# A pre-norm attention and expert layer on one core: v copied by ScalarE, tasks dealt anew over 64 slots, the end in half products

## The chip, the cores and the metric

The kernel runs on one core of a Trainium2 chip. The metric is the device time of one execution in microseconds (us), the median of three runs. A core has five engines that take their instructions in order and wait for one another by semaphores: TensorE (PE; its weight loads are shown as PEld), VectorE (DVE), ScalarE (ACT), GpSimd (POOL) and SyncE (SP), which here issues the transfers.

## The reference

The input x is 8 batches of 512 tokens of 128 numbers, float32. Cut to what matters:

```python
x = x + attn(layernorm(x))        # 16 heads of 8; q, k, v = tlin(.)
x = x + experts(layernorm(x))
# tlin(x, w, s, b) = x @ w.T * s + b
# attn: softmax(q @ k.T / sqrt(8)) @ v over 512 keys, then tlin with w_o
# experts: softmax over 10 gate logits, the best two, renormalised over the 8 true experts,
#          out = sum over e of weight_e * (x @ expert_w[e] + expert_b[e])
```

## The kernel before

**Tiles and slots.** The work runs in bodies of 64 slots, one body for each batch and a few ahead and behind (bodies -2 to 9; body b holds the exps of batch b). A slot has, on TensorE, one matmul of transposed scores (64 rows by 512, tile "st", L875) for ScalarE and one of plain scores (tile "s", L889) for VectorE, 31 slots further on (LEAD). ScalarE takes exp of the first into `probs` (L620). VectorE takes the negated maximum of each row of the second (L681). GpSimd splits these maxima into bfloat16 parts (`split0` to `split3`, L453 to L458), TensorE transposes them (`rows0` to `rows3`, L944), ScalarE copies them out and SyncE puts them into a spare row of q, so that exp sees scores less their maximum. Sixteen times a body a "beat" of four matmuls multiplies four tiles of `probs` by v with a column of ones (`values`, L907, `VALUES_AT`); the tile is `v_ones`, in which v's columns of 8 stand at a pitch of 41. After eight beats ScalarE copies the sums (`take_pv`, L578).

**Tasks.** Everything else is a task with a slot, a lag in bodies and a ring of banks (table `TASKS`): `xn_t` (transposed normalised x), `q`, `k`, `v` (projections), `ctx1` and `ctx0` (transposed context sums, divided by the ones' sum on VectorE, L699 and L701), `ctx_t`, `proj` (output projection and residual x1, L707), `xn2_t`, `logits`, and eight half-rows of experts, `e0a` to `e3b`: number t is a quarter of the batch's tokens, a and b are four experts each. TensorE does a slot's scores, then its beats, then its tasks. Ring A is three banks of accumulators emptied by ScalarE, ring D four emptied by VectorE; each holds score tiles and tasks in one order of places (`ring_places`), and the matmul of a place waits until the place three (or four) before it is emptied. ScalarE and VectorE meet their tiles in the same order.

**Around the change.** VectorE takes v with its scale and bias in one operation (L690), ScalarE copies ctx_t plainly (L582, which is the line of all its plain copies). VectorE has the gate of 17 small steps (L751 to L795), one in each of slots 33 to 49, and multiplies the "a" products by the gate's weights (L719). ScalarE copies the "b" products raw and GpSimd weighs them (L482); GpSimd sums eight experts in a `mix` (L489, L492, L494, L498), makes `x_bias` (L551), both normalisations (L463 to L470, L502 to L510) and the splits of q and k (L330 to L333, L540), in the order of `POOL_ORDER`. `prod` has two buffers, so the products of quarter t wait for the mix of quarter t - 2.

**The end.** Body 8 has no scores. There the last batch's context is projected, normalised and gated, quarters 2 and 3 of batch 6 are still mixed (`POOL_LAST`), and the last batch's experts follow: VectorE adds quarters 1 to 3 expert by expert (`last_sums`, L737, 24 operations), ScalarE copies e0a and e0b raw and GpSimd weighs and mixes them. Idle matmuls (`keep_warm`) stand where TensorE would pause: 10 behind the last expert product of batch 6, 2 behind xn2_t. The output of each batch leaves from one tile y.

## Time and profile before

| | |
|---|---|
| median of 3 runs | 483.72 us (483.21 to 484.44) |
| the profiled execution's own time | 483.1 us |
| its span, first to last instruction | 481.3 us |
| TensorE busy (granted clock 0.997) | 453.1 us, 94% |
| VectorE busy | 418.3 us, 87% |
| ScalarE busy | 330.4 us, 69% |
| GpSimd busy | 269.5 us, 56% |

The span is that of one profiled execution; its own time is 1.8 us more. Matmuls overlap in the records and their ends are modelled, so a share of 94% does not say that TensorE has only 6% to give. A time in square brackets in a row is the engine's idle time before the instruction, with what ended it; in rows grouped by line it stands behind the bar.

### The profile page before, as it was taken

The numbers are of one execution on the slowest core, as the hardware profiler recorded it, in microseconds if no ns is written. First come the engines' busy times: TensorE is split into PE (matmuls) and PEld (weight loads), VectorE is DVE, ScalarE is ACT, GpSimd is POOL, SyncE is SP. The second block draws the span as 40 slices with busy tenths as digits, with TensorE's granted clock in tenths as the row PEclk, the third lists the DMA queues.
The fourth block names the chain that finished last, engine by engine and source line by source line (L and its number), as shares of the span: only waits on it lengthen the run. The fifth ranks groups of instructions, "written<-read, shape, count | busy, mean of one in ns | idle before, by whom it ended". The sixth has DMA issues, their size and how long they took to land.

```text
span 481.3 us, 8625 instructions
## 1 busy us (share of the span) xinstructions
PE 453.1 (94%) x2884; PEld 151.8 (32%) x2886; DVE 418.3 (87%) x906; ACT 330.4 (69%) x635; POOL 269.5 (56%) x429
## 2 busy tenths in 40 slices
PE   6999999998999999999999999999999999999895
PEld 5433222332233322432233322332233322332241
DVE  6699899989989899989989899989988999974257
ACT  3127889787777868687777868687776777777400
POOL 7769362354463865557764765658753346152554
PEclk9999999999999999999999999999999999999998
DMA  7412000200021002200031002200021000000001
GB/s 253 148 35 80 24 3 29 96 19 3 12 93 38 1 3 82 81 3 1 25 100 41 3 1 67 96 3 3 23 90 50 3 3 23 3 1 25 0 2 44
DMA packets 19498, 19.40 MB, mean 40 GB/s; under 512 B 3831, under 2 KB 17021, under 8 KB 19454
## 3 DMA queue, kind: packets, MB, share of 16 engines
q1 hardware_dynamic: 18654, 18.19, 11.3%
q10 hardware_dynamic: 800, 0.66, 0.4%
q8 instruction: 23, 0.38, 0.4%
q14 instruction: 21, 0.17, 0.1%
HBM read 3.23 MB, written 2.10 MB: 11 GB/s over the span
## 4 chain that ended last, share of the span: by engine, by line
PE 69%; DVE 19%; ACT 6%; issue 3%; POOL 2%; POOLq 0%; DVEq 0%; ACTq 0%
PE pv_bank L907 22%; PE a_bank L875 15%; DVE neg_max L681 13%; PE d_bank L986 7%; PE d_bank L889 6%; ACT probs L620 4%; PE a_bank L986 3%; PE a_bank L953 3%; PE d_bank L957 2%; PE d_bank L982 2%; PE d_bank L973 2%; PE pv_bank L862 1%; PE d_bank L963 1%; ACT xn_t L582 1%; PE a_bank L967 1%
## 5 line engine op out<-in xcount | busy, mean ns | idle before, releaser
L681 DVE TENSOR_REDUCE neg_max<-d_bank 128x1 f32<-128x512 f32 x512 | 322.8, 679 | 23.8 <-PE d_bank L889 22.5
L620 ACT ACTIVATE probs<-a_bank 128x512 f32<-128x512 f32 x512 | 273.8, 596 | 66.6 <-PE a_bank L875 65.5
L875 PE MATMUL a_bank<-q_rows,k_rows 64*128 64x512 bf16 x512 | 157.3, 382 | 9.9 <-ACT probs L620 3.2
L889 PE MATMUL d_bank<-k_rows,q_rows 64*128 64x512 bf16 x512 | 162.1, 382 | 3.7 <-DVE neg_max L681 3.0
L907 PE MATMUL pv_bank<-probs,v_ones 128*32 128x512 f32 x1024 | 136.4, 604 | 0.8 <-ACT probs L620 0.7
L875 PEld LDWEIGHTS a_bank<-q_rows,k_rows 64*128 64x128 bf16 x512 | 36.5, 93 | 158.0 <-ACT probs L620 111.2
L453 POOL TENSOR_TENSOR max_parts<-neg_max,zeros 128x16 bf16<-128x16 f32 x32 | 7.0, 220 | 93.3 <-DVE neg_max L681 93.3
L489 POOL TENSOR_TENSOR sum<-prod 128x512 f32<-128x512 f32 x29 | 36.8, 1271 | 22.2 <-DVE prod L719 19.8
L889 PEld LDWEIGHTS d_bank<-k_rows,q_rows 64*128 64x128 bf16 x512 | 37.4, 93 | 23.5 <-DVE neg_max L681 21.1
L986 PE MATMUL d_bank<-w_exp,xn_t 128*128 128x512 f32 x78 | 43.0, 639 | 0.0
L719 DVE TENSOR_TENSOR prod<-d_bank,combine_w 128x512 f32<-128x512 f32 x35 | 23.9, 684 | 14.8 <-PE d_bank L986 14.4
L482 POOL TENSOR_TENSOR prod<-prod,combine_w 128x512 f32<-128x512 f32 (+1 forms) x22 | 23.7, 1078 | 21.6 <-DVE prod L719 17.2
L582 ACT COPY prod<-a_bank 128x512 f32<-128x512 f32 x23 | 13.5, 585 | 30.3 <-PE a_bank L986 30.3
L907 PEld LDWEIGHTS pv_bank<-probs,v_ones 128*32 128x32 f32 x1024 | 20.2, 108 | 41.9 <-issue 35.6
L582 ACT COPY xn_t<-a_bank 128x512 f32<-128x512 f32 x16 | 9.4, 589 | 26.2 <-PE a_bank L948 17.9
L986 PE MATMUL a_bank<-w_exp,xn_t 128*128 128x512 f32 x50 | 25.5, 594 | 0.0
L540 POOL CAST qk_parts<-qk_full 128x512 bf16<-128x512 f32 x14 | 8.5, 609 | 28.3 <-ACT qk_full L606 28.3
L492 POOL TENSOR_TENSOR sum<-sum 128x256 f32<-128x256 f32 x29 | 21.0, 725 | 2.3
L582 ACT COPY max_rows<-a_bank 16x512 bf16<-16x512 bf16 x32 | 17.9, 559 | 1.8 <-PE a_bank L944 1.8
L330 POOL TENSOR_TENSOR qk_parts<-qk_full,qk_parts 128x512 bf16<-128x512 f32 x15 | 17.4, 1157 | 2.6 <-ACT qk_full L606 1.4
L333 POOL TENSOR_TENSOR qk_parts<-qk_rest,qk_parts 128x512 bf16<-128x512 f32 x15 | 17.4, 1157 | 1.2
L331 POOL TENSOR_TENSOR qk_rest<-qk_full,qk_parts 128x512 f32<-128x512 f32 x15 | 17.3, 1156 | 0.0
(127 smaller groups left out, 475.8 us busy)
## 6 DMA issues: line engine op xcount, KB each, us to landing
q_rows<-qk_parts SPq DMA_DIRECT2D x96, 64.0 KB, 2.1
k_rows<-qk_parts SPq DMA_DIRECT2D x86, 64.0 KB, 2.1
x_all<-x SPq DMA_DIRECT2D x8, 256.0 KB, 6.3
layer_out<-y SPq DMA_DIRECT2D x8, 256.0 KB, 2.0
k_rows<-qk_parts ACTq DMA_DIRECT2D x10, 64.0 KB, 2.3
w_exp<-experts SPq DMA_DIRECT2D x1, 512.0 KB
q_rows<-max_rows SPq DMA_DIRECT2D x32, 16.0 KB
q_rows<-zero_rows SPq DMA_DIRECT2D x6, 64.0 KB
```

What stands on the lines that cost most here:

```text
L330: eng.tensor_tensor(qk_parts[:, n, 1, :], full, qk_parts[:, n, 0, :], ALU.subtract).then_inc(qk_split[n], 1)
L482: pool.tensor_tensor(prod[:, t % 2, raw, :], prod[:, t % 2, raw, :], combine_w[:, b % 2, t, raw].unsqueeze(2).to_broadcast(four), ALU.mult ...
L489: pool.tensor_tensor(sum4[:, :, :], prod[:, t % 2, 0:4, :], prod[:, t % 2, 4:8, :], ALU.add)\
L492: pool.tensor_tensor(sum2[:, :, :], sum4[:, 0:2, :], sum4[:, 2:4, :], ALU.add).then_inc(mixed, 1)
L582: act.copy(to, of).then_inc(a_done, 1)
L620: act.activation(probs[:, a % NPROBS, :], a_tile("st", a)[:, :], ACT.Exp).then_inc(a_done, 1)
L681: V.reduce_max(neg_max[:, n % 2, t, c:c + 1], d_tile("s", u)[:, :], AX_X, negate=True)\
L719: V.tensor_tensor(prod_of(dve, b, name), bank[:, :].rearrange("p (e d) -> p e d", e=4), combine_w[:, b % 2, t, 4 * half:4 * half + 4].unsq ...
L875: T_.matmul(a_tile("st", a)[:, :], k_rows[b % 2][strip, pair, keys], q_rows[b % 2][strip, pair, :], start=True, stop=True).then_inc(a_fill ...
L889: T_.matmul(d_tile("s", u)[:, :], q_rows[b % 2][strip, pair, queries], k_rows[b % 2][strip, pair, :], start=True, stop=True).then_inc(d_fi ...
L907: last = T_.matmul(pv_bank[32 * c:32 * c + 32, :], v_ones[b % 2][:, at:at + 32], probs[:, (SLOTS * b + 4 * beat + c) % NPROBS, :], start=b ...
L986: last = T_.matmul(bank[:, :], xn2_t[:, b % 2, P * t:P * t + P], w_exp[:, 512 * half:512 * half + 512], start=False, stop=True)
```

## The change

It does six things.

1. v goes to ring A, slot 11: ScalarE copies it without scale and bias. As the weights of a softmax sum to one, scale and bias act the same on the normalised sums, and they go into ScalarE's copy of ctx_t (features are on partitions there, so both are one number for a partition). The vectors transferred at the start lose v's bias.
2. Tasks move: e1 from slot 4 to 0, ctx1 to 5, xn_t to 21, ctx0 to 44, e0 from 51 (ahead of rows0) to 54 (behind it); two beats move, 38 to 39 and 45 to 43; the statistics of x from slots 10 and 11 to 8 and 9; the gate's exp from 36 to 38.
3. GpSimd does mix1 behind the normalisation, not ahead of x_bias.
4. In bodies 7 and 8: e1 of batch 6 from slot 61 to 63, e2 and e3 earlier, and e2a, e2b and e3a each in two products of 256 columns, the first some slots ahead. Six idle matmuls, not ten.
5. mix3 of batch 6 waits on GpSimd until the last gate is complete; ScalarE weighs e0a and e0b of the last batch, four operations of 128x128 each, when the gate is complete, in place of two raw copies and GpSimd's product.
6. The last batch has an output tile of its own, `y_last`, and the 24 sums another order: quarter 3's last four experts stand at the end.

The helpers `a_taken`, `d_taken`, `a_made`, `d_made`, `a_tile` and `d_tile` become `taken`, `made` and `tile_of`, which look up the ring.

```diff
-WARM_FIRST, WARM_LAST, WARM_COPY = 40, 10, 2
+WARM_FIRST, WARM_LAST, WARM_COPY = 40, 6, 2
...
 TASKS = (
-    (4, "e1a", -2, "D"), (4, "e1b", -2, "A"), (4, "ctx1", -1, "D"), (6, "rows1", 0, "A"), (11, "ctx_t", -1, "A"),
-    (13, "v", 1, "D"), (15, "e2a", -2, "D"), (15, "e2b", -2, "A"), (17, "proj", -1, "D"), (20, "xn_t", 2, "A"),
+    (0, "e1a", -2, "D"), (0, "e1b", -2, "A"), (5, "ctx1", -1, "D"), (6, "rows1", 0, "A"), (11, "ctx_t", -1, "A"),
+    (11, "v", 1, "A"), (15, "e2a", -2, "D"), (15, "e2b", -2, "A"), (17, "proj", -1, "D"), (21, "xn_t", 2, "A"),
     (21, "rows2", 0, "A"), (28, "xn2_t", -1, "A"), (28, "q", 2, "A"), (28, "k", 2, "A"), (30, "logits", -1, "D"),
-    (37, "e3a", -2, "D"), (37, "e3b", -2, "A"), (40, "rows3", 0, "A"), (43, "ctx0", 0, "D"), (51, "e0a", -1, "D"),
-    (51, "e0b", -1, "A"), (53, "rows0", 1, "A"),
+    (37, "e3a", -2, "D"), (37, "e3b", -2, "A"), (40, "rows3", 0, "A"), (44, "ctx0", 0, "D"), (53, "rows0", 1, "A"),
+    (54, "e0a", -1, "D"), (54, "e0b", -1, "A"),
 )
...
-FIRST_BODY = {"xn_t": 41, "q": 45, "k": 48, "rows0": 53}
-
-SOON = {"e0a": 53, "e0b": 53, "e1a": 61, "e1b": 61}
-LAST_BODY = {"e2a": 9, "e2b": 13, "e3a": 22, "e3b": 26}
+COPIED = ("rows0", "rows1", "rows2", "rows3", "xn_t", "xn2_t", "v")
+
+FIRST_BODY = {"xn_t": 41, "q": 46, "k": 48, "rows0": 53}
+
+SOON = {"e0a": 53, "e0b": 53, "e1a": 63, "e1b": 63}
+LAST_BODY = {"e2a": 2, "e2b": 9, "e3a": 20, "e3b": 22}
+
+FIRST_HALF = {"e2a": -1, "e2b": 3, "e3a": 13}
 
 LAST_BATCH = ("e1a", "e2a", "e3a", "e0a", "e0b", "e1b", "e2b", "e3b")
 
 EARLY_BIASES = ("e0a", "e0b", "e1a")
 BIAS_BESIDE = {"e2a": "e1b", "e3a": "e2b"}
-LAST_AT = 35
-
-
-VALUES_AT = (8, 11, 13, 20, 23, 26, 32, 35, 38, 45, 47, 50, 56, 59, 62, 66)
+LAST_AT = 45
+
+
+VALUES_AT = (8, 11, 13, 20, 23, 26, 32, 35, 39, 43, 47, 50, 56, 59, 62, 66)
 PV_AT = {1: 2, 0: 35}
-STATS_AT, AGGR_AT = 10, 11
+STATS_AT, AGGR_AT = 8, 9
 STATS2_AT, AGGR2_AT, CENTRE2_AT = 18, 19, 20
-GATE_AT, GATE_EXP_AT = 33, 36
-POOL_ORDER = ("split1", "biases", "mix1", "x_bias", "norm", "split2", "norm2", "ksplit", "split3", "mix2", "qsplit",
+GATE_AT, GATE_EXP_AT = 33, 38
+POOL_ORDER = ("split1", "biases", "x_bias", "norm", "mix1", "split2", "norm2", "ksplit", "split3", "mix2", "qsplit",
               "split0", "mix3", "mix0")
 POOL_LATE = ("split1", "x_bias", "mix1", "split2", "norm2", "split3", "mix2", "mix3", "mix0", "late1")
 POOL_LAST = ("x_bias", "late2", "norm2", "late3", "mix0")
...
-V_BV, V_BO, V_BG, V_SCALES, V_END = 0, 4 * P, 5 * P, 5 * P + TOPW, 5 * P + TOPW + 4
...
+V_BO, V_BG, V_SCALES, V_END = 0, P, P + TOPW, P + TOPW + 4
...
+            if b < 1 and name in ("xn_t", "q", "k") or b == B - 1 and name in ("ctx_t", "xn2_t"):
+                return "A"
...
+            if name == "v":
+                return v_columns(b % 2)[:, :, 0:HD], bank[:, :].rearrange("p (n d) -> p n d", d=HD)
+            return xn_t[:, :], bank[:, :]
+
+        def y_of(b):
+            return y_last if b == B - 1 else y
 
...
-                if (f"e{t}b", b) in a_at:
+                if (f"e{t}b", b) in a_at and b < B - 1:
...
-                if t == 0:
+                if t == 0 and b < B - 1:
                     wait(pool, y_free, 16 * b)
-                pool.tensor_tensor(y[:, t, :], sum1[:, :], x1[:, b % 2, t, :], ALU.add).then_inc(mixed, 1)
+                pool.tensor_tensor(y_of(b)[:, t, :], sum1[:, :], x1[:, b % 2, t, :], ALU.add).then_inc(mixed, 1)
...
                     if name.startswith("late"):
+                        if name == "late3":
+
+                            pool.wait_ge(gate, GATE_STEPS * B)
                         mix(B - 2, int(name[-1]))
...
+                bank = tile_of(name, b)
+                if name in COPIED:
+                    if name.startswith("rows"):
+                        wait(act, rows_max, 16 * (4 * b + int(name[-1]) - 1))
+                    if name == "v" and b < 2:
+                        act.wait_ge(v_ones_set[b], 2)
+                    to, of = copy_of(b, name)
+                    made(act, name, b)
+                    act.copy(to, of).then_inc(a_done, 1)
                 elif name == "ctx_t":
-                    take(b, name, ctx_t[:, :], bank[:, :])
-                elif name == "xn2_t":
-                    take(b, name, xn2_t[:, b % 2, :], bank[:, :])
+
+                    made(act, name, b)
+                    act.activation(ctx_t[:, :], bank[:, :], ACT.Identity, scale=scales[:, 2:3],
+                                   bias=qkv_bias_nat[:, 2:3]).then_inc(a_done, 1)
...
+                elif b == B - 1:
+                    t, half = e_of(name)
+                    weighed = prod_of(act, b, name)
+                    made(act, name, b)
+                    act.wait_ge(gate, GATE_STEPS * B)
+                    for e in range(4):
+                        last = act.activation(weighed[:, e, :], bank[:, P * e:P * e + P], ACT.Identity,
+                                              scale=combine_w[:, b % 2, t, 4 * half + e:4 * half + e + 1])
+                    last.then_inc(a_done, 1)
                 else:
-                    take(b, name, prod_of(act, b, name).rearrange("p e d -> p (e d)"), bank[:, :])
+                    raw = prod_of(act, b, name)
+                    made(act, name, b)
+                    act.copy(raw.rearrange("p e d -> p (e d)"), bank[:, :]).then_inc(a_done, 1)
...
-                if name == "v":
-                    if b < 2:
+                bank = tile_of(name, b)
+                made(dve, name, b)
+                if name in COPIED:
+                    if name.startswith("rows"):
+                        wait(dve, rows_max, 16 * (4 * b + int(name[-1]) - 1))
+                    if name == "v" and b < 2:
                         dve.wait_ge(v_ones_set[b], 2)
-                    V.scalar_tensor_tensor(
-                        out=v_columns(b % 2)[:, :, 0:HD],
-                        in0=bank[:, :].rearrange("p (n d) -> p n d", d=HD), scalar=scales[:, 2:3],
-                        in1=b_v_all.rearrange("p (n d) -> p n d", d=HD),
-                        op0=ALU.mult, op1=ALU.add).then_inc(d_done, 1)
+                    to, of = copy_of(b, name)
+                    V.tensor_copy(to, of).then_inc(d_done, 1)
...
                 b = B - 1
-                dve.wait_ge(y_free, 16 * b)
                 dve.wait_ge(gate, GATE_STEPS * B)
-                for e in range(NE):
-                    for t in range(1, QT):
-                        name = f"e{t}{'ab'[e // 4]}"
-                        if e % 4 == 0 and (name, b) in a_at:
-                            a_made(dve, name, b)
-                        elif e % 4 == 0:
-                            d_made(dve, name, b)
-                        if e > 0:
-                            dve.wait_ge(last_mixed[t], e)
-                        V.scalar_tensor_tensor(
-                            out=y[:, t, :], in0=e_tile(name, b)[:, P * (e % 4):P * (e % 4) + P],
-                            scalar=combine_w[:, b % 2, t, e:e + 1],
-                            in1=y[:, t, :] if e else x1[:, b % 2, t, :], op0=ALU.mult, op1=ALU.add)\
-                            .then_inc(last_mixed[t], 1)
+
+                order_of = [(e, t) for e in range(4) for t in (1, 2, 3)] + \
+                           [(e, t) for e in range(4, NE) for t in (1, 2)] + [(e, 3) for e in range(4, NE)]
+                for e, t in order_of:
+                    name = f"e{t}{'ab'[e // 4]}"
+                    if e % 4 == 0:
+                        made(dve, name, b)
+                    if e > 0:
+                        dve.wait_ge(last_mixed[t], e)
+                    V.scalar_tensor_tensor(
+                        out=y_last[:, t, :], in0=tile_of(name, b)[:, P * (e % 4):P * (e % 4) + P],
+                        scalar=combine_w[:, b % 2, t, e:e + 1],
+                        in1=y_last[:, t, :] if e else x1[:, b % 2, t, :], op0=ALU.mult, op1=ALU.add)\
+                        .then_inc(last_mixed[t], 1)
...
+            def expert_half(b, name, part):
+
+                bank, filled = bank_free(b, name)
+                if part == 0:
+                    expert_biases(b, name)
+                t, half = e_of(name)
+                cols = slice(2 * P * part, 2 * P * part + 2 * P)
+                last = T_.matmul(bank[:, cols], xn2_t[:, b % 2, P * t:P * t + P],
+                                 w_exp[:, 512 * half + cols.start:512 * half + cols.stop], start=False, stop=part == 1)
+                if part == 1:
+                    last.then_inc(filled, 1)
+
             def task(b, name):
+                if b == B - 2 and name in FIRST_HALF:
+                    expert_half(b, name, 1)
+                    return
...
+                    for name, at in FIRST_HALF.items():
+                        if (body, s) == (B - (at < 0), at % SLOTS):
+                            expert_half(B - 2, name, 0)
...
-        "vectors": np.concatenate([np.tile(a["attn_b_v"][v_order], 4), a["attn_b_o"], a["ffn_gate_b"]] + scalars),
-        "qk_biases": np.stack([a["attn_b_q"][qk_order], a["attn_b_k"][qk_order]], axis=1),
+        "vectors": np.concatenate([a["attn_b_o"], a["ffn_gate_b"]] + scalars),
+        "qkv_biases": np.stack([a["attn_b_q"][qk_order], a["attn_b_k"][qk_order], a["attn_b_v"][v_order]], axis=1),
```

## Rows read from the trace of the kernel before

**Rows 1.** Windows: length, then busy us (instructions) of PE, PEld, DVE, ACT, POOL

```profile
185.21:239.86 54.65, 52.67 (x344) 17.20 (x344) 50.09 (x109) 41.45 (x81) 34.75 (x53) 1.00 0.11 37
...
451.93:481.30 29.37, 21.77 (x83) 9.16 (x84) 17.26 (x59) 3.76 (x7) 15.67 (x20) 0.95 0.05 19
```

**Rows 2.** VectorE by line, 185.21 to 239.86 us: busy us, mean ns | idle before

```profile
L690 DVE SCALAR_TENSOR_TENSOR v_ones<-d_bank,vec_all 128x512 f32<-128x512 f32 x1 | 0.8, 752 | 0.5 <-PE d_bank L957 0.5
L707 DVE SCALAR_TENSOR_TENSOR x<-d_bank,vec_all,x_bias 128x512 f32<-128x512 f32 x1 | 0.8, 751 | 0.0
L773 DVE SCALAR_TENSOR_TENSOR g<-g,order 128x40 f32<-128x40 f32 x1 | 0.7, 717 | 0.0
```

**Rows 3.** ScalarE by line, same stretch

```profile
L606 ACT ACTIVATE qk_full<-a_bank,qk_bias,qk_scale 128x512 f32<-128x512 f32 x2 | 1.6, 777 | 0.3 <-PE a_bank L953 0.3
...
L582 ACT COPY ctx_t<-a_bank 128x512 f32<-128x512 f32 x1 | 0.6, 587 | 0.4 <-PE a_bank L967 0.4
L628 ACT ACTIVATE g<-g 128x40 f32<-128x40 f32 x1 | 0.2, 238 | 0.0
```

**Rows 4.** Chain of waits, same body: start us, us, what

```profile
215.16 0.18 DVE neg_max L681
...
228.14 0.39 PE d_bank L889
```

**Rows 5.** Timeline of TensorE, four places of that body: start us, us, instruction

```profile
204.58 0.39 PE L944 MATMUL a_bank<-identity_bf,max_parts 128*16 128x128 bf16 x4
205.01 0.39 PE L875 MATMUL a_bank<-q_rows,k_rows 64*128 64x512 bf16 x1
...
205.83 0.64 PE L907 MATMUL pv_bank<-probs,v_ones 128*32 128x512 f32 x4
...
225.71 0.39 PE L875 MATMUL a_bank<-q_rows,k_rows 64*128 64x512 bf16 x1
...
226.25 1.06 PE L907 MATMUL pv_bank<-probs,v_ones 128*32 128x512 f32 x8
...
231.91 0.39 PE L875 MATMUL a_bank<-q_rows,k_rows 64*128 64x512 bf16 x1
...
234.45 0.64 PE L907 MATMUL pv_bank<-probs,v_ones 128*32 128x512 f32 x4
...
238.95 0.39 PE L875 MATMUL a_bank<-q_rows,k_rows 64*128 64x512 bf16 x1
...
240.34 0.64 PE L907 MATMUL pv_bank<-probs,v_ones 128*32 128x512 f32 x4
```

**Rows 6.** Timeline of VectorE behind v in body 0

```profile
47.27 4.27 DVE L681 TENSOR_REDUCE neg_max<-d_bank 128x1 f32<-128x512 f32 x7
```

**Rows 7.** Timeline of GpSimd in the body of rows 1

```profile
190.23 1.04 POOL L482 TENSOR_TENSOR prod<-prod,combine_w 128x512 f32<-128x512 f32 x1 [3.02 <-DVE prod L719]
...
194.46 1.29 POOL L551 TENSOR_TENSOR x_bias<-x_all,vec_all 128x512 f32<-128x512 f32 x1
...
201.53 0.22 POOL L453 TENSOR_TENSOR max_parts<-neg_max,zeros 128x16 bf16<-128x16 f32 x1 [2.08 <-DVE neg_max L681]
...
230.37 0.22 POOL L458 TENSOR_TENSOR max_parts<-neg_rest,max_parts 128x16 bf16<-128x16 f32 x1
```

**Rows 8.** Timeline of GpSimd and VectorE in the end

```profile
459.22 1.27 POOL L489 TENSOR_TENSOR sum<-prod 128x512 f32<-128x512 f32 x1 [3.62 <-DVE prod L719]
...
462.79 0.20 POOL L556 TENSOR_TENSOR var_eps<-mean_var,eps 128x4 f32<-128x4 f32 x1
...
473.75 1.90 POOL L482 TENSOR_TENSOR prod<-prod,combine_w 128x1024 f32<-128x1024 f32 x1 [4.22 <-ACT prod L582]
...
460.88 0.38 DVE L836 BATCH_NORM_AGGREGATE mean_var<-stats 128x2 f32<-128x6 f32 x4
```

**Rows 9.** Timeline of VectorE, gate steps of the last batch

```profile
468.01 0.50 DVE L756 TENSOR_TENSOR g<-logits,g 128x40 f32<-128x40 f32 x1
...
470.32 0.20 DVE L773 SCALAR_TENSOR_TENSOR g<-g,order 128x40 f32<-128x40 f32 x1
```

More of the change, by code:

```diff
@@ L235, in build @@
         y = sb("y", [P, QT, P])
+        y_last = sb("y_last", [P, QT, P])
         w_loaded = sem("w_loaded")
@@ L364, in put_max_rows @@
             def put_max_rows(b, g):
-                a_taken(sync, f"rows{g}", b)
+                taken(sync, f"rows{g}", b)
                 sync.dma_start(q_rows[b % 2][MAX_ROW::MAX_STEP, 2 * g:2 * g + 2, :], max_rows[:, g % 2, :])\
@@ L449, in part @@
                     return max_parts[:, r, :, :].rearrange("p t (h k c) -> p t h k c", h=2, k=4)[:, :, :, k, :]
-                d_taken(pool, "s", 16 * n + 15)
+                taken(pool, "s", 16 * n + 15)
                 if n >= 2:
-                    a_made(pool, f"rows{(g + 2) % 4}", b - (g < 2))
+                    made(pool, f"rows{(g + 2) % 4}", b - (g < 2))
                 pool.tensor_tensor(part(0), whole, zeros[:, :, :, :], ALU.add).then_inc(max_split, 1)
@@ L808, in _ @@
             aggregate(1)
-            a_taken(dve, "k", 0)
-            split_qk(dve, 0, 1, a_tile("k", 0)[:, :], d_bank[ND - 1])
+            taken(dve, "k", 0)
+            split_qk(dve, 0, 1, tile_of("k", 0)[:, :], d_bank[ND - 1])
             for body in BODIES:
@@ L826, in _ @@
                         if s == STATS2_AT:
-                            d_taken(dve, "proj", b)
+                            taken(dve, "proj", b)
                             for t in range(QT):
@@ L898, in values @@
                 g, t = beat // 4, beat % 4
-                a_taken(pe, "st", SLOTS * b + 4 * beat + 3)
+                taken(pe, "st", SLOTS * b + 4 * beat + 3)
                 if beat == 0:
-                    d_taken(pe, "v", b)
+                    taken(pe, "v", b)
                 if beat % 8 == 0:
@@ L951, in task @@
                         pe.wait_ge(w_loaded, W_DMAS * 16)
-                    a_taken(pe, "xn_t", b)
+                    taken(pe, "xn_t", b)
                     last = T_.matmul(bank[:, :], w_qk_t[:, "qk".index(name), :], xn_t[:, :], start=True, stop=True)
                 elif name == "v":
-                    a_taken(pe, "xn_t", b)
+                    taken(pe, "xn_t", b)
                     for t in range(QT):
@@ L964, in task @@
                 elif name == "ctx_t":
-                    d_taken(pe, "ctx1", b)
+                    taken(pe, "ctx1", b)
                     for t in range(QT):
@@ L970, in task @@
                 elif name == "proj":
-                    a_taken(pe, "ctx_t", b)
+                    taken(pe, "ctx_t", b)
                     for t in range(QT):
@@ L979, in task @@
                 elif name == "logits":
-                    a_taken(pe, "xn2_t", b)
+                    taken(pe, "xn2_t", b)
                     for t in range(QT):
```

103 lines of the change are left out of this document (47 added, 56 removed).

## The prediction

> **What bounds the kernel now.** I read the windows first, body by body [rows 1]. Bodies 2 to 5, four alike to 0.01 us, take 54.65 us each, and in the one shown TensorE shows 52.67 us busy, VectorE 50.09, ScalarE 41.45, GpSimd 34.75. No engine has a comfortable lead: TensorE and VectorE are both within 10% of the body. So a cut in one engine's work pays only in the stretch where that engine is the late one, and the chain of waits says which stretch this is [rows 4]. From slot 33, where the gate steps begin, to slot 49 it runs on VectorE, from 215.16 to 228.14 us: 13.0 us. In the other 41.7 us of the body it runs on TensorE with short detours.
>
> Next, TensorE's own price of a slot. Two slots (four score matmuls) between 225.71 and the beat at 226.25 take 0.54 us [rows 5], so a slot is 0.23 and a change to another kind of matmul 0.08. Against that, in the same group:
> - Slots 22 and 23 behind rows2's transposes (204.58 to 205.01, 0.43): the next beat comes at 205.83, after 0.82 us; own work is 2 x 0.23 + 0.08 = 0.54. About 0.3 us is lost: ScalarE has a copy and three exps to do.
> - Slots 52 to 56 with rows0 behind e0: 231.91 to 234.45 = 2.54 us, own work 5 x 0.23 + 0.43 + 0.24 = 1.8. About 0.75 lost: ScalarE has the e0b copy, rows0 and five exps, TensorE has nothing long.
> - Slots 63, 0, 1 and 2: 238.95 to 240.34 = 1.39, own work 4 x 0.23 + 0.08 = 1.0. 0.4 lost, the last held by an exp.
>
> Last, the end [rows 1, 8]: 29.37 us from the last exp on, a single chain with little beside it.
>
> **v to ScalarE.** VectorE loses one instruction of 0.75 us a body [rows 2], at slot 13. In the steady body VectorE had waited 0.5 us just before it (idle column): it lies in the stretch bound by TensorE, whose matmuls for v stay. Worth nothing there. In body 0 it is different: behind v seven maxima run back to back, 4.27 us or 0.61 each [rows 6], so VectorE is late there and the time saved counts once: 0.75 less its overlap with the next, -0.6.
> What ScalarE gains in work: a copy of 128x512. Nearest row: a copy from a bank at 587 ns [rows 3]. The strided destination is not in the trace for ScalarE. On VectorE it costs nothing visible: 0.752 strided, against 0.751 for the contiguous form of the same operation (L707) [rows 2]. Below: 0.5 us, its overlap with the next taken off. Above: twice the copy, 1.2. I take 0.6. What hides it: the 1.09 us of v's matmuls and the beat of slot 13 behind them. Behind the copy on its queue stand exp 12 to 14 and behind these beat 3 at slot 20, seven slots later. Body 0 and 1 also wait for the zeroed v tile, long set. The A banks are three: ctx_t and v fill two of them, the slot behind needs the third, whose exp is done. At 1.2 us the cover is just used up; above 1.5 each further 0.1 costs 0.1 a body.
>
> **Scale and bias on ctx_t.** The copy of 587 becomes the form with scale and bias that q and k have, 777 ns [rows 3]: +0.19 a body, hidden behind v's matmuls in the steady bodies, bare once, in the end. The Trainium skill, ScalarE: Activation LUTs, What ACT_TABLE_LOAD costs, gives about 93 ns for each per-partition operand; two of them make 0.19, and the trace agrees (777 against 587).
>
> **The tasks dealt around it.** These pay by filling the three losses above.
> - e1 from slot 4 to slot 0: two pairs of products, some 2 us on TensorE, stand between slots 0 and 1. ScalarE catches up there, and the 0.4 us goes. What is thinner is slots 3 to 8: six exps, rows1 and ctx_raw on ScalarE, 6 x 0.5 + 0.5 + 0.6 = 4.1 us, against 6 x 0.23 + two transposes of 0.5 = 2.6 on TensorE. The three A banks let TensorE run up to 1.5 us ahead, which is what it needs. Gain 0.3 to 0.4; worst, the loss moves from slot 1 to slot 7, gain 0.
> - xn_t from 20 to 21, beside rows2: a transpose of 0.6 us more between exps. Gain 0.3.
> - e0 behind rows0 (54), not ahead of it: 0.75 lost goes, but rows0 now comes 2 us sooner and needs the maxima of slot 48 split by GpSimd. GpSimd ends that split at 230.59 [rows 7], 2.45 us after the release at 228.14 [rows 4]; TensorE needs 0.3 for a slot, 1.0 for the beat and 0.8 for three slots, 2.1. A wait of some 0.4 is new (bounds 0 and 0.75, the whole loss). Gain 0.35.
> - beats 38 to 39 and 45 to 43, ctx0 43 to 44, gate exp 36 to 38: all inside the stretch bound by VectorE, whose instructions don't change: 0.
> - statistics from 10 to 8: same instructions. Worth 0 by itself; but mix1 now stands behind the normalisation on GpSimd. Before, mix1 runs from 190.23 until x_bias starts at 194.46, 4.2 us, and split2 at 201.53 comes after 2.08 us of idle [rows 7]. The normalisation keeps its end, so mix1 behind it eats the idle 2.1 us and delays split2 by up to 2.1, less what its earlier statistics give back (up to 1): to about 203. Rows2 was due at 204.58 [rows 5] and is due some 0.7 sooner with the gains above; split2 takes about 1. I charge 0.25 a body for that.
> Sum, bodies 2 to 6: 0.35 + 0.3 + 0.35 - 0.25 = 0.75 to 1.0; I take 0.9, x 5 = 4.5. Body 1 has no e1 at its head and no mix1: 0.65. Body 7 has no rows0: 0.65. The head stays: TensorE works off its warming matmuls, and v's copy, behind ScalarE's DMA issues of the k rows, is wanted only by the first beat. The smaller vectors transfer is off its path too.
>
> **The end.** Before, mix2 of batch 6 runs from 459.22 for 3.6 us. So var_eps starts at 462.79 though mean_var was ready at 461.26, and xn2 waits for it: 1.5 us [rows 8]. Now e2a's first half stands in the shadow of the last exp (body 7's last beat waited for it) and its other half and e2b's first beside ctx_raw's copy. mix2 starts some 2.4 us sooner and is over by 460.3. I reckon 0.5 for the last beat, 0.2 for projection's other neighbours, 1.35 for var_eps no longer late (what is late next is mean_var itself), less 0.19 for ctx_t: -1.9. Six warming matmuls in place of ten only end before xn2 arrives. In the gate the step at 468.01 took 0.50 us beside GpSimd's mix3, and one like it (a second is as long) where the one at 470.32 took 0.20 [rows 9]; the new wait puts mix3 behind the gate: -0.5. Behind that wait stand mix3, mix0 and SyncE's last two outputs. mix3 (3.6 us) now comes after the gate, ahead of mix0, and ScalarE's eight weighings replace GpSimd's product of 1.90 us [rows 8]. Their size, 128x128, is in no row: between 0.24 (128x40) and 0.78 (128x512 with scale and bias) [rows 3]; nearer the small one, 0.34, so 2.7 us, hidden behind mix3; at 0.78 mix0 would start 2.6 late. GpSimd after the gate: two mixes of at most 3.6, where it had some 1.4 us of waiting for the copies, 1.90 and one mix: +0.3, beside VectorE's sums. VectorE's 24 sums keep their number, but the last four now follow one another: +0.45. Net of the end: -1.9 - 0.5 + 0.45 = -2.0.
>
> Sum: 0.6 + 0.65 + 4.5 + 0.65 + 2.0 = 8.4 us off the profiled execution's 483.1 us (span 481.3 and 1.8 around it): 474.7. The three timed runs have a median of 483.72, 0.6 higher: **475.3 us**.
>
> **The rivals.**
> 1. *VectorE's stretch takes it back.* Whatever is won before slot 33 is only held in the banks, and the steady bodies keep their 54.65; the end and body 0 remain: 2.0 + 0.6, so 481.1. For it: VectorE's 50.09 of 54.65. Against: its maxima had idle time ahead of slot 33. 13%.
> 2. *GpSimd's new order is late.* split2 behind mix1 holds rows2 by 1 us a body where I charge 0.25: 5 x 0.75 = 3.8 less, 479. For it: it is due within half a microsecond. 12%.
> 3. *The gate steps collide with GpSimd: slower.* In the 13 us stretch the step of L773 took 717 ns, and 0.20 us in the end, where GpSimd was idle [rows 2, 9]; one more step is as long. All else moves by about 1 us against GpSimd's row of splits and mixes, so which step is held is drawn anew. Each held step costs 0.5 us, as the difference of the two says, on the path. Two more a body use up the gain; four more make 2.1 - 0.9 = +1.2 a body, x 7, less the end: about 489. For it: about half of the 17 steps read two tiles of SBUF and GpSimd is busy almost throughout. Against: both sides hang on the same release (the k copy and slot 32), so the phase should move little. 10%. The Trainium skill, SBUF — State Buffer, Who interferes with whom, says that a VectorE instruction with two SBUF inputs and a GpSimd instruction that reads SBUF exclude one another for a whole instruction; by that rule any of these steps may be held, and the trace agrees for L773, 717 ns against 200.
> 4. *The order does more:* the 13 us stretch shrinks too, as fewer steps are held: 1 us a body, 469. 8%.
>
> **How the numbers follow.** Forecast 57% (472 to 479). What a measurement here can tell from no change is 0.3%, 1.5 us. Faster: 57 + 12 + 8 and half of rival 1 and a little more, 0.84; within: 0.06; slower: 0.10. The range takes in v's copy at twice the cost, the weighings at 0.78 and rival 2, and part of 1 and 4: 470.5 to 482.
>
> **What would show it.** Right: bodies 2 to 5 near 53.7 us, VectorE busy 0.7 less in each; slots 63 to 2, 21 to 23 and 53 to 56 at their own pitch; the VectorE stretch still 13 us; var_eps right behind mean_var in the end. Wrong: a body at 54.6 with more idle VectorE (rival 1), rows2's transposes held by GpSimd's split2 (2), gate steps over 0.5 us in number (3).

## The result, and the profile after

| | before | after |
|---|---|---|
| median of 12 runs each, side by side | 484.49 us (483.21 to 484.89) | 481.46 us (481.3 to 483.3) |
| profiled execution, its own time | 483.1 | 481.5 |
| its span | 481.3 | 479.7 |

The ratio is 0.9957, interval 0.9947 to 0.9968: 0.43% faster, 3.0 us. The forecast was 8.4 us, so the sign was right and the size was not; 481.46 lies inside the stated range of 470.5 to 482 only because its slow edge made room for the rivals. The two profiled executions stand only 1.6 us apart; the rest of the 3.0 is in the runs of before of that comparison, of which most lay in the upper of its two groups of times (about 483.5 and 484.7, with granted clocks of 0.997 and 0.994).

The first reading is again by stage. From the first exp of each body to that of the next, in both traces (us); body 7 goes to the start of the last exp, where the end begins:

| | head | body 0 | 1 | 2 | 3 | 4 | 5 | 6 | 7 | end |
|---|---|---|---|---|---|---|---|---|---|---|
| before | 33.91 | 46.37 | 50.28 | 54.66 | 54.65 | 54.65 | 54.65 | 52.02 | 50.74 | 29.36 |
| after | 34.17 | 45.89 | 49.41 | 54.86 | 55.95 | 54.73 | 54.74 | 51.54 | 47.55 | 30.83 |
| forecast of the difference | 0 | -0.6 | -0.65 | -0.9 | -0.9 | -0.9 | -0.9 | -0.9 | -0.65 | -2.0 |
| measured | +0.26 | -0.48 | -0.87 | +0.20 | +1.30 | +0.08 | +0.09 | -0.48 | \*\* | -1.72 \*\* |

\*\* Body 7 and the end together, forecast -2.65: work moved from the one into the other. Bodies 0 and 1 behaved about as forecast, body 6 gave half and body 7 with the end two thirds. The head's 0.26 is this execution's own: two kernels below with the same head took 33.92 and 33.94. The four steady bodies, 2 to 5, should have given 3.6 us and took 1.7.

Windows of after (length, then busy us and instructions of TensorE, its loads, VectorE, ScalarE, GpSimd, then granted clock, DMA share, GB/s). First body 5, body 3 and the end, then four short stretches inside body 3:

```profile
295.01:349.75 54.74, 53.00 (x345) 17.38 (x346) 50.27 (x108) 42.30 (x82) 34.72 (x53) 1.00 0.11 37
184.34:240.28 55.94, 54.05 (x345) 17.14 (x346) 50.39 (x108) 42.28 (x82) 34.74 (x53) 0.97 0.11 36
448.84:479.70 30.86, 23.85 (x91) 10.06 (x91) 18.09 (x61) 4.96 (x14) 14.56 (x19) 0.99 0.05 18
225.00:226.00 1.00, 0.60 (x5) 0.25 (x9) 0.97 (x4) 0.00 (x0) 0.00 (x0) 1.00 0.00 0
226.00:228.00 2.00, 2.00 (x14) 0.29 (x6) 2.00 (x7) 0.21 (x1) 0.00 (x0) 0.55 0.00 0
228.00:230.00 2.00, 2.00 (x12) 0.20 (x8) 2.00 (x7) 1.37 (x3) 0.94 (x5) 0.59 0.00 0
230.00:232.00 2.00, 1.65 (x17) 0.53 (x13) 1.68 (x4) 1.53 (x4) 1.92 (x2) 1.00 0.00 0
```

Against [rows 1]: ScalarE's 41.45 us became 42.30, as v's copy (0.63) and the form with scale and bias (+0.19) say. VectorE's 50.09 became 50.27, although it lost an instruction of 0.75 us. So others of its instructions have grown by about 0.9 us. Body 3 is 1.2 us longer than body 5 for a reason of its own: for part of it the granted clock was near 0.5 of full speed, the 1.2 GHz level.

VectorE by line and form in body 5 (busy us, mean ns, idle before) shows what has grown:

```profile
L799 DVE TENSOR_TENSOR g<-g 128x40 f32<-128x40 f32 x1 | 1.1, 1126 | 0.0
...
L785 DVE TENSOR_TENSOR g<-g 128x40 f32<-128x40 f32 x1 | 0.8, 780 | 0.0
...
L794 DVE SCALAR_TENSOR_TENSOR g<-g,order 128x40 f32<-128x40 f32 x1 | 0.7, 719 | 0.0
...
L792 DVE TENSOR_TENSOR g<-g 128x40 f32<-128x40 f32 x1 | 0.4, 394 | 0.0
```

L794 is the step that [rows 2] had as L773, with 717 ns, and is unchanged. L799 was L778 and took 407 ns in the trace of before: 0.72 of the 0.9 is here, the rest is spread in small parts over the others. The timeline of VectorE around it, and that of GpSimd (start us, us, instruction), body 5 of after:

```profile
333.70 0.68 DVE L699 TENSOR_REDUCE neg_max<-d_bank 128x1 f32<-128x512 f32 x1
334.29 1.13 DVE L799 TENSOR_TENSOR g<-g 128x40 f32<-128x40 f32 x1
335.34 0.68 DVE L699 TENSOR_REDUCE neg_max<-d_bank 128x1 f32<-128x512 f32 x1
335.94 0.34 DVE L721 RECIPROCAL inv_sum<-d_bank 128x32 f32<-128x32 f32 x1
336.32 0.42 DVE L723 TENSOR_TENSOR ctx_tok<-d_bank,inv_sum 128x256 f32<-128x256 f32 x1
```

```profile
332.98 1.16 POOL L336 TENSOR_TENSOR qk_rest<-qk_full,qk_parts 128x512 f32<-128x512 f32 x1
334.21 1.16 POOL L338 TENSOR_TENSOR qk_parts<-qk_rest,qk_parts 128x512 bf16<-128x512 f32 x1
```

The gate step starts 0.08 us after GpSimd's subtraction began and ends when that ends. The maxima around it, which read a bank, take 0.68 us all through, also beside GpSimd's instructions. What was ahead of that step before, ctx0's reciprocal and product (0.34 and 0.42 us), is now behind it: that is the change of ctx0 from slot 43 to slot 44. TensorE pays for it, timeline of body 5:

```profile
334.65 0.38 PE L896 MATMUL a_bank<-q_rows,k_rows 64*128 64x512 bf16 x1
...
336.08 0.39 PE L910 MATMUL d_bank<-k_rows,q_rows 64*128 64x512 bf16 x1 [1.05 <-DVE neg_max L699]
...
340.79 0.38 PE L980 MATMUL a_bank<-identity_bf,max_parts 128*16 128x128 bf16 x4 [0.18 <-POOL max_parts L463]
```

Before, the one idle time in that place was 0.51 us:

```profile
224.40 0.39 PE L889 MATMUL d_bank<-k_rows,q_rows 64*128 64x512 bf16 x1 [0.51 <-DVE neg_max L681]
```

The idle time of 0.25 us behind slot 1, a part of the late slot that [rows 5] show, is gone. The 0.18 is the new wait of rows0 for GpSimd's split; it stands in the place of one of 0.19 for ScalarE's copy. In the chain of waits (start us, us, what) the stretch held by VectorE is now

```profile
324.47 0.19 DVE neg_max L699
...
334.37 1.05 DVE g L799
...
339.51 0.07 issue
```

15.0 us, where [rows 4] had 13.0, and it now leaves VectorE through GpSimd's split for rows0, no longer straight to a score matmul.

In slots of a steady body (exp start, us from the body's first exp): slot 24 came at 22.04 before and at 21.55 after, slot 33 at 29.84 and 29.36, slot 44 at 38.50 and 38.16, slot 57 at 50.66 and 50.75. So half a microsecond is won ahead of the gate, 0.34 of it is still there at slot 44, and all of it is gone at slot 57.

### The profile page after: what moved, and what is told of

Same layout as the page of the kernel before. It is cut to its first block, busy times and chain, and to the rows that moved or that the text cites. A ratio compares the mean times of both kernels' runs of the same rounds, so it can differ in the third digit from the quotient of the medians.

```text
span 479.7 us, 8641 instructions
## 1 busy us (share of the span) xinstructions
PE 454.3 (95%) x2888; PEld 153.4 (32%) x2888; DVE 416.2 (87%) x898; ACT 338.1 (70%) x649; POOL 267.7 (56%) x428
## 4 chain that ended last, share of the span: by engine, by line
PE 50%; DVE 17%; ACT 4%; issue 3%; POOL 1%; POOLq 0%; DVEq 0%
PE pv_bank L928 16%; PE a_bank L896 11%; DVE neg_max L699 9%; PE d_bank L1022 6%; PE d_bank L910 4%; ACT probs L638 4%; PE a_bank L1022 3%; PE d_bank L1009 2%; PE a_bank L989 2%; PE d_bank L1018 1%; DVE y_last L758 1%; PE d_bank L948 1%; DVE g L799 1%; PE a_bank L993 1%; PE a_bank L1003 1%
## 5 line engine op out<-in xcount | busy, mean ns | idle before, releaser
L910 PEld LDWEIGHTS d_bank<-k_rows,q_rows 64*128 64x128 bf16 x512 | 37.5, 93 | 27.8 <-DVE neg_max L699 25.5
L1022 PE MATMUL d_bank<-w_exp,xn_t 128*128 128x512 f32 x72 | 39.6, 638 | 0.0
L627 ACT COPY prod<-a_bank 128x512 f32<-128x512 f32 x21 | 12.3, 586 | 28.1 <-PE a_bank L1022 26.2
L1022 PE MATMUL a_bank<-w_exp,xn_t 128*128 128x512 f32 x50 | 25.5, 594 | 0.0
L487 POOL TENSOR_TENSOR prod<-prod,combine_w 128x512 f32<-128x512 f32 x21 | 21.9, 1042 | 5.3 <-DVE prod L741 5.0
L468 POOL TENSOR_TENSOR var_eps<-mean_var,eps 128x4 f32<-128x4 f32 x7 | 1.4, 202 | 31.5 <-DVE mean_var L678 31.5
```

Of the source, the lines that this page charges most:

```text
L487: pool.tensor_tensor(prod[:, t % 2, raw, :], prod[:, t % 2, raw, :], combine_w[:, b % 2, t, raw].unsqueeze(2).to_broadcast(four), ALU.mult ...
L910: T_.matmul(tile_of("s", u)[:, :], q_rows[b % 2][strip, pair, queries], k_rows[b % 2][strip, pair, :], start=True, stop=True).then_inc(d_f ...
L1022: last = T_.matmul(bank[:, :], xn2_t[:, b % 2, P * t:P * t + P], w_exp[:, 512 * half:512 * half + 512], start=False, stop=True)
```

## The experiments

The theory: the forecast gains of the steady body are there, and one gate step held by a GpSimd instruction, through ctx0's slot, takes them back (the mechanism of my rival 3, in one step). Rival: what is won ahead of slot 33 is always lost in VectorE's stretch, whatever stands in it (rival 1). Each kernel below is the changed kernel with one edit, unless it says *before*. Ratios are to the kernel before, run beside it on the same chip. The profiled pieces are compared by stage, since a stretch at the lower clock, about 3.4 us long, comes in the head, a body or the end of some executions and makes that stage longer: by 0.9 us in one kernel's body 1, by 1.2 to 1.3 in a steady body or the end, by 2.0 to 2.1 in the head.

### ctx0 back to slot 43

```diff
-    (44, "ctx0", 0, "D")
+    (43, "ctx0", 0, "D")
```

> The changed kernel with ctx0 back from slot 44 to 43, nothing else. Theory: in the stretch bound by VectorE (slots 33 to 49) the gate step L799 took 1130 ns where its like takes 200 to 400, held by the last subtraction of GpSimd's qsplit, because ctx0's reciprocal and product (0.75 us) no longer stand ahead of it. With ctx0 back the step takes 0.4 us, the stretch 14.9 us and not 15.6, a steady body 54.0 and not 54.7, and TensorE is no longer idle for over 1 us there, so the granted clock stays up in all bodies (1.2 us in body 3): 477.5 to 478.5 us. Rival, VectorE's own work bounds the body whatever the phase: 481.4 within 0.5. Rival, the stall merely moves to rows0: 481.

480.07 us, ratio 0.9928 (0.9907 to 0.9949). Windows, a steady body, and its gate step:

```profile
238.42:292.44 54.02, 53.11 (x345) 17.27 (x346) 49.55 (x108) 42.18 (x82) 34.71 (x53) 1.00 0.11 37
```

```profile
L799 DVE TENSOR_TENSOR g<-g 128x40 f32<-128x40 f32 x1 | 0.4, 406 | 0.0
```

The step fell from 1126 to 406 ns, VectorE's busy time by 0.72 us and the body by 0.72 us (54.74 to 54.02). With the step free, the body is 0.63 below before: the gain was not lost for want of room in VectorE's stretch, so rival 1 falls. In body 0 and body 7 slot 43 is the worse one, by 0.28 and 0.55. The total missed the 477.5 to 478.5 expected: the clock stayed up in the steady bodies, but the end had a stretch at the lower one and took 32.11 us instead of 30.83, and the head took 34.74 instead of 34.17.

### Before, with ctx0 at slot 44 alone

```diff
-    (43, "ctx0", 0, "D")
+    (44, "ctx0", 0, "D")
```

> The kernel before with one edit of the change alone: ctx0 from slot 43 to 44. Theory: the gate step L778 then starts 0.7 us sooner, just behind the start of GpSimd's subtraction L333, is held for all of it and takes 1.13 us, not 0.41; the four steady bodies take 55.4 us, not 54.65, and TensorE idles over a microsecond there, which may bring a drop of the granted clock: 486.5 to 488 us. Rival, ctx0's slot is worth nothing by itself: 483.6.

487.17 us, ratio 1.0079 (1.0053 to 1.0105): slower, by one number in a table. Window of a steady body, then the gate step and GpSimd's subtraction from the timelines of body 3:

```profile
241.69:297.06 55.37, 53.22 (x344) 17.30 (x344) 50.82 (x109) 41.46 (x82) 34.75 (x53) 1.00 0.11 37
```

```profile
226.06 1.12 DVE L778 TENSOR_TENSOR g<-g 128x40 f32<-128x40 f32 x1
```

```profile
225.97 1.16 POOL L333 TENSOR_TENSOR qk_parts<-qk_rest,qk_parts 128x512 bf16<-128x512 f32 x1
```

The held step is the same, 1123 ns where it had 407, and the body the same 0.72 longer (55.37 against 54.65). The cause of the longer body is shown from both sides: taken out of the new kernel and put into the old one. Here slot 44 costs in body 0 and body 7 too, 0.27 and 0.43. TensorE's idle time over a microsecond did not come: it was 0.24 and 0.43 us, so the 1.05 us of the changed kernel needs more than the held step.

### GpSimd's mix2 ahead of ksplit, in both kernels

```diff
-POOL_ORDER = (... "norm2", "ksplit", "split3", "mix2", "qsplit",
+POOL_ORDER = (... "norm2", "mix2", "ksplit", "split3", "qsplit",
```

This changes no instruction, only what GpSimd does while VectorE runs its 17 gate steps. In the new kernel:

> The changed kernel with GpSimd's mix2 ahead of ksplit instead of behind split3, where GpSimd has been idle for 4 us, so that qsplit ends 4 us sooner and GpSimd is idle from slot 40 to 48. Theory: gate steps held by GpSimd are what lengthens VectorE's stretch: L794 and L799 (0.72 and 1.13 us) go back to 0.2 each, L785 may stay held; the stretch shrinks by 1.3 us or more, body 53.3 to 53.5, and no clock loss: 474 us. Rival, VectorE's maxima alone bound the stretch or TensorE takes over at once: 479 or more.

473.48 us, ratio 0.9791 (0.9760 to 0.9821). In the kernel before:

> The kernel before with the same move of mix2 ahead of ksplit, nothing else. Theory of the held gate steps: L773 (0.72) and L771 and L778 go back to 0.2, L764 may stay held by qsplit; 0.8 us a body, six bodies: 479.5 us. Rival, held steps are not on the path: 484.3.

480.23 us, ratio 0.9922 (0.9901 to 0.9943). Window of a steady body of the first, then its gate steps in body 3:

```profile
235.42:288.46 53.04, 52.45 (x345) 17.30 (x346) 48.58 (x108) 42.30 (x83) 34.67 (x53) 1.00 0.12 38
```

```profile
216.97 0.60 DVE L787 SCALAR_TENSOR_TENSOR g<-g 128x40 f32<-128x40 f32 x1
...
219.50 0.18 DVE L794 SCALAR_TENSOR_TENSOR g<-g,order 128x40 f32<-128x40 f32 x1
...
220.90 0.18 DVE L799 TENSOR_TENSOR g<-g 128x40 f32<-128x40 f32 x1
```

L794 took 719 and now 183 ns, L799 1126 and now 181, L785 780 and now 220, L792 394 and now 182; only L777 (548) and L787 (602) are held, where they took 316 and 284. The body is 53.04, 1.70 shorter than the changed kernel's 54.74; VectorE's busy time is 1.69 less. In the old kernel the same move took bodies 2 to 5 from 54.65 to 53.73. The changed kernel with mix2 early is the fastest here, 2.1% faster than before. Between the two kernels with mix2 early a steady body differs by 0.69 (53.73 less 53.04): what v and the dealt tasks win is kept through VectorE's stretch here too, now with ctx0 at slot 44.

### v back to VectorE

```diff
-    (11, "v", 1, "A")
+    (13, "v", 1, "D")
```

VectorE then copies it plainly; scale and bias stay on ctx_t.

> The changed kernel with v copied by VectorE on ring D at slot 13, as before the change (a plain copy, scale and bias still on ctx_t). Theory: v lies in the stretch that TensorE bounds, so its place is worth nothing in the steady bodies; body 0 gets 0.5 us longer: 481.9 us. Rival, VectorE bounds the body on the whole and v's 0.66 us counts in each of eight: 486. Rival, ScalarE's copy and the fuller ring A cost something at slot 11: under 481.

483.93 us, ratio 0.9988 (0.9969 to 1.0007).

```profile
242.11:297.04 54.93, 53.19 (x345) 17.38 (x346) 50.70 (x109) 41.67 (x81) 34.69 (x53) 1.00 0.11 37
```

Body 0 is 0.54 longer than in the changed kernel, body 1 0.45 and each of the bodies 2 to 6 about 0.20. So v's move, with ring and slot, is worth 2.0 us, not the 0.6 of body 0 alone. ScalarE's copy into the strided tile took 0.62 to 0.63 us, and the forecast's 0.6 was right.

### The tasks one at a time

e1 and ctx1 back to slot 4; e0 back to slot 51, ahead of rows0; GpSimd's mix1 back ahead of x_bias, with the statistics at slots 10 and 11:

```diff
-    (0, "e1a", -2, "D"), (0, "e1b", -2, "A"), (5, "ctx1", -1, "D")
+    (4, "e1a", -2, "D"), (4, "e1b", -2, "A"), (4, "ctx1", -1, "D")
```

> The changed kernel with e1 and ctx1 back at slot 4 (from 0 and 5). Theory read from the trace of the change: the loss ahead of the last beat only moved from slots 63 to 2 into slots 5 to 8, where ScalarE's exps hold TensorE for 0.55 us; undone, a steady body differs by 0.1 us at most, 481 to 482.3 us. Rival, the term of the prediction: e1 at slot 0 gains 0.35 us in each of six bodies, undone 483.5.

```diff
-    (53, "rows0", 1, "A"), (54, "e0a", -1, "D"), (54, "e0b", -1, "A")
+    (51, "e0a", -1, "D"), (51, "e0b", -1, "A"), (53, "rows0", 1, "A")
```

> The changed kernel with e0 back at slot 51, ahead of rows0. Theory from the trace of the change: rows0 waits for split0 (TensorE stands 0.3 us) and the stretch from the beat of slot 50 to that of 56 is 4.8 us, where it was 5.0 before; undone a body is 0.2 us longer, 54.9 us. Rival, the term of the prediction, 0.35 a body: 55.1.

```diff
-STATS_AT, AGGR_AT = 8, 9
+STATS_AT, AGGR_AT = 10, 11
-POOL_ORDER = ("split1", "biases", "x_bias", "norm", "mix1", "split2",
+POOL_ORDER = ("split1", "biases", "mix1", "x_bias", "norm", "split2",
```

> The changed kernel with GpSimd's mix1 ahead of x_bias and the statistics at slots 10 and 11, as before. Theory: in the trace of the change split2 ends 0.7 us before rows2 wants it, so the new order holds nobody and undoing it changes no body: 54.73 us. Rival, the charge of the prediction, 0.25 a body: 54.5.

Medians 483.97 (0.9981, 0.9963 to 0.9999), 482.25 (0.9969, 0.9953 to 0.9984) and 481.19 us (0.9945, 0.9925 to 0.9965). The steady body of each, one fence for each kernel in this order:

```profile
242.36:297.20 54.84, 52.84 (x344) 17.44 (x344) 50.17 (x108) 42.47 (x82) 34.67 (x53) 1.00 0.11 37
```

```profile
240.58:295.48 54.90, 52.92 (x345) 17.23 (x346) 50.36 (x108) 42.25 (x82) 34.66 (x53) 1.00 0.11 37
```

```profile
240.01:294.73 54.72, 52.98 (x345) 17.37 (x346) 50.28 (x108) 42.27 (x82) 34.73 (x53) 1.00 0.11 37
```

Against the changed kernel's 54.74: e1's place is worth 0.11 a body, e0's 0.16 and GpSimd's order nothing. The first median is 2.5 us above the changed kernel's and 0.11 a body doesn't explain it; its two executions with the highest granted clock, 0.997, took 481.55, so the stage lengths are the better measure. With v's 0.20 the three make 0.47 of the 0.63 us that a body gains once no more steps are held; the remaining 0.16 lies between slots 20 and 24 (the changed kernel is 0.31 us ahead of before at slot 20 and 0.49 at slot 24), where xn_t was moved, and was not run alone.

### The end: its tasks, and the wait of mix3

First the end's tasks, halves and ten idle matmuls (`WARM_LAST`) as before; then the new kernel without the wait that puts mix3 behind the gate:

```diff
-SOON = {"e0a": 53, "e0b": 53, "e1a": 63, "e1b": 63}
-LAST_BODY = {"e2a": 2, "e2b": 9, "e3a": 20, "e3b": 22}
-FIRST_HALF = {"e2a": -1, "e2b": 3, "e3a": 13}
+SOON = {"e0a": 53, "e0b": 53, "e1a": 61, "e1b": 61}
+LAST_BODY = {"e2a": 9, "e2b": 13, "e3a": 22, "e3b": 26}
+FIRST_HALF = {}
```

> The changed kernel with the tasks of bodies 7 and 8 as before: e1 of batch 6 at slot 61, e2 and e3 at 9, 13, 22 and 26 in whole products, ten idle matmuls. The wait of mix3, ScalarE's weighings and the order of the sums stay. Theory: the new places win 0.6 us up to the last beat and 0.9 ahead of xn2 (GpSimd's mix2 out of the way) and lose 0.3 at ctx1, 1.2 in all: 482.7 us; with ten idle matmuls a drop of the granted clock in the end is less likely. Rival, the halves are worth nothing: 481.5.

```diff
-            if name == "late3":
-                pool.wait_ge(gate, GATE_STEPS * B)
```

> The changed kernel without the wait that puts mix3 of batch 6 behind the last gate on GpSimd, nothing else (no data needs it). Theory: two gate steps are held by mix3 again, the gate takes 4.5 us and not 3.8, the 24 sums on VectorE still end last: +0.7, 482.2 us. Rival, GpSimd with two mixes behind the gate sets the end, and the wait costs: under 481.

482.82 us (0.9980, 0.9962 to 0.9997) and 481.79 us (0.9970, 0.9952 to 0.9988). By stage, body 7 and the end took 79.24 us with the old tasks against the changed kernel's 78.38, 0.86 more, where 1.2 was expected. Without the wait they took 78.92, 0.54 more, and the last batch's gate 4.60 us against 4.07: close to the 0.5 forecast.

### Ten idle matmuls again, and the two slots joined

Both start from the kernel with mix2 early.

```diff
-WARM_FIRST, WARM_LAST, WARM_COPY = 40, 6, 2
+WARM_FIRST, WARM_LAST, WARM_COPY = 40, 10, 2
```

> The changed kernel with mix2 ahead of ksplit (as in a_mix2_early) and ten idle matmuls behind the last expert product of batch 6, not six. In the trace of a_mix2_early the granted clock is at half for 3.4 us among the last expert products, after TensorE had idled ahead of xn2_t, and its end is 1.3 us longer. Theory: four more idle matmuls (0.9 us) close that gap at no cost and the clock stays up: 472.2 us. Rival, the drop comes from the gaps behind xn2_t or elsewhere: 473.5.

474.63 us, ratio 0.9795 (0.9767 to 0.9823). In the profiled execution of the kernel with mix2 early the clock fell in the end (columns as above):

```profile
458.00:461.00 3.00, 3.00 (x6) 0.60 (x4) 2.55 (x13) 0.24 (x1) 0.00 (x0) 0.51 0.00 0
461.00:464.00 3.00, 3.00 (x10) 1.19 (x9) 2.27 (x10) 0.22 (x1) 2.00 (x2) 1.00 0.00 0
```

and two of its product matmuls took 1.95 us, where two of the same form took 1.13 once it had risen:

```profile
457.38 1.95 PE L1022 MATMUL d_bank<-w_exp,xn_t 128*128 128x512 f32 x2
...
461.71 1.13 PE L1022 MATMUL d_bank<-w_exp,xn_t 128*128 128x512 f32 x2
```

With ten idle matmuls the end took 30.83 us instead of 32.12 and had no such stretch, but the head of the same execution had one and took 36.03 instead of 33.92. The lowest times are 472.6 and 473.0. Whether the four matmuls keep the clock up can't be told from this one profiled execution and the overlapping runs.

```diff
-    (44, "ctx0", 0, "D")
+    (43, "ctx0", 0, "D")
+                order_of = [(e, t) for e in range(NE) for t in (1, 2, 3)]
```

The second line is the old order of the last sums.

> The changed kernel with mix2 ahead of ksplit, ctx0 at slot 43 and the 24 last sums with the quarters taking turns to the end. Theory: with no step held at slot 43 any more ctx0's slot is worth 0 (bodies 53.04 as in a_mix2_early), the sums save 0.25 us, 6.45 for 6.7: 473.2 us. Rival, ctx0's slot gives 0.7 a body by itself: 470.5.

476.07 us, ratio 0.9833 (0.9808 to 0.9859): worse than mix2 early alone, by 2.6 us in the medians and 1.25 in the lowest times. The profiled execution, at 476.91, had the lower clock from 25.5 to 32.2 us of its head, which took 37.16 us, 3.2 more than that of mix2 early; by stages the edits themselves cost 1.2. Its steady body, and the first of VectorE's last sums that waits:

```profile
238.40:291.42 53.02, 52.18 (x345) 17.23 (x346) 48.56 (x108) 42.15 (x83) 34.60 (x53) 1.00 0.12 38
```

```profile
469.91 0.35 DVE L757 SCALAR_TENSOR_TENSOR y_last<-a_bank,combine_w,y_last 128x128 f32<-128x128 f32 x1 [0.72 <-PE a_bank L1021]
```

Once mix2 stands elsewhere, ctx0's slot is worth nothing in the steady body (53.02 against 53.04), while it costs 0.35 in body 6 and 0.54 in body 7. The last sums took 7.14 us in the old order, with 0.72 us of waiting for e3b's products, and 6.71 in the new: in this kernel the order that I charged with 0.45 saves 0.43.

## Why the prediction was right in sign and wrong in size

**The step that failed** is the one sentence "beats 38 to 39 and 45 to 43, ctx0 43 to 44, gate exp 36 to 38: all inside the stretch bound by VectorE, whose instructions don't change: 0". The instructions don't change, but their order does, and with it which of them meets which GpSimd instruction. ctx0's slot is +0.72 us in each of the bodies 2 to 5, 2.9 in all. It is set against 0.28 + 0.55 that it gives back in the bodies 0 and 7. Of the 6.8 us between the 8.4 forecast and the 1.6 between the profiled executions, this step is 2.9, the lower clock in body 3 1.2, the other terms of bodies 2 to 5 together 1.1 (4 x 0.27), body 7 and the end 0.9; the rest, 0.7, lies in the head and the other bodies.

I had the mechanism: rival 3, 0.5 us a held step, taken from [rows 2, 9]. It was not applied to the one place where the order in the stretch is changed. Rows for that were there, in the timelines of before over the stretch of [rows 4]:

```profile
224.96 0.34 DVE L699 RECIPROCAL inv_sum<-d_bank 128x32 f32<-128x32 f32 x1
225.34 0.42 DVE L701 TENSOR_TENSOR ctx_tok<-d_bank,inv_sum 128x256 f32<-128x256 f32 x1
225.68 0.41 DVE L778 TENSOR_TENSOR g<-g 128x40 f32<-128x40 f32 x1
```

```profile
224.87 1.16 POOL L333 TENSOR_TENSOR qk_parts<-qk_rest,qk_parts 128x512 bf16<-128x512 f32 x1
```

Before, the step starts at 225.68 and ends with the subtraction, 0.41 later. With the two ctx0 instructions behind it, it starts where the reciprocal did, at 224.96, 0.09 us behind the subtraction's start, and, ending with it as before, takes 1.1 us: as measured. The argument against the rival, that both sides hang on the same release, was true of the two engines' starting points and said nothing of VectorE's own order. The price was too small as well: 0.5 came from a step that was held in part, and what was left of the other's 1.16 when the step started held L799 for some 0.95 us. The rule cited from the Trainium skill, SBUF — State Buffer, "Who interferes with whom", holds here: L799 with two SBUF inputs is held until the GpSimd instruction ends, and the maxima from a bank are not held.

**The other steady terms** gave together 0.63 a body where I had 0.9. The sum itself was rounded up: 0.35 + 0.3 + 0.35 - 0.25 is 0.75, and nothing in it carries the 0.9. The three gains were the right way and too large, and two terms were wrong the other way.
- e1: 0.11 against 0.35. The late slot did go (TensorE has no idle time there in the trace of after), but at slot 5 only 0.14 us is left of it and at slot 9 0.12: the thinner slots behind the products took back the rest. That is near what I had as the worst case.
- e0 behind rows0: 0.16 against 0.35. The new wait for GpSimd's split is there, 0.18 us of TensorE idle where 0.4 was reckoned.
- xn_t beside rows2: at most 0.16 against 0.3, by difference.
- GpSimd's order, charged with 0.25: nothing. split2 runs from 312.37 to 313.37 in body 5 and rows2's transposes come at 314.08 with no wait; rival 2 falls.
- v in the steady bodies: 0.20 against nothing. VectorE's idle time just ahead of v had been taken to mean that its queue is not late in the stretch behind it; by the stage lengths it is. In body 1, where I had no term for it, it is 0.45.

**Head and first bodies**: +0.26 and -0.48 against 0 and -0.6, -0.87 against -0.65.

**Body 7 and the end**: -1.7 against -2.65. Timeline of VectorE, GpSimd and ScalarE in the end of after:

```profile
461.06 0.69 DVE L861 TENSOR_TENSOR x_centred<-x,mean_var 128x512 f32<-128x512 f32 x1
461.10 0.71 POOL L561 TENSOR_TENSOR var_eps<-mean_var,eps 128x4 f32<-128x4 f32 x1 [1.09 <-DVE mean_var L857]
463.07 0.69 DVE L866 TENSOR_TENSOR xn<-x_centred,rstd 128x512 f32<-128x512 f32 x1 [0.73 <-POOL rstd L564]
...
466.84 0.20 DVE L777 TENSOR_TENSOR g<-logits,g 128x40 f32<-128x40 f32 x1
...
471.00 2.18 ACT L621 ACTIVATE prod<-a_bank,combine_w 128x128 f32<-128x128 f32 x8 [3.69 <-PE a_bank L1022]
```

Between mean_var and xn the kernel won 0.94 and not 1.35. GpSimd is in time now, as forecast [rows 8], and so it meets VectorE's x_centred, which starts with it: var_eps takes 0.71 us, for 128x4, where the steady body has it at 0.20. That is the same exclusion with the engines' roles exchanged, and about half a microsecond on the path. The gate won 0.67 against 0.5 (0.54 of it by the wait of mix3). The eight weighings of ScalarE took 2.18 us where 2.7 was taken.

What the halves were to win was mostly not there: up to mean_var, body 7 and the end together won 0.34 us, where 0.65 + 0.5 + 0.2 - 0.19 was forecast. The last beat ends 0.56 sooner in the stage, but then TensorE does two half products of e2 and the biases of the second around ctx_raw's copy, and the transposes of ctx_raw start 1.42 us behind the beat, where it was 0.80. TensorE, before and after:

```profile
454.44 0.63 PE L963 MATMUL d_bank<-identity,ctx_raw 128*128 128x128 f32 x4 [0.80 <-ACT ctx_raw L578]
```

```profile
454.60 0.60 PE L999 MATMUL d_bank<-identity,ctx_raw 128*128 128x128 f32 x4
```

ScalarE's copy was over at 454.30 and 453.84. Behind them 0.4 us is won up to x1, though ctx_t costs its 0.20 more there.

The sums cost 0.25 against 0.45, for the reason given: the last of them follow one another and start 0.38 us apart, the others 0.26. VectorE's last sums of after, from its chain of waits:

```profile
475.40 0.61 DVE y_last L758 x2
...
476.03 0.36 DVE y_last L758
```

**The total** came out near rival 1's 481.1, but not by its mechanism. What was won ahead of slot 33 was not merely held in banks: with the step free the body is shorter by the full sum. That it lies so near is luck. Beside the held step the changed kernel also lost to the clock, which body 3 of the profiled execution shows at 1.2 us.
